# A metaformer kernel on eight cores: Filter's spectra read through GpSimd's queue, Project's norm chain and the filter matrices' joins moved between stages

## The chip, the cores and the metric

One Trainium2 chip, all eight cores, one launch; no core talks to another. Each core has TensorE (PE; its weight loads are shown as PEld), VectorE (DVE), ScalarE (ACT), GpSimd (POOL) and SyncE (SP), which issues most DMAs. The metric is the time on the device, in microseconds (us), of the slowest core, as the median of several runs.

## The reference, cut to what matters

The input is x, (2, 32, 128, 128) in float32: two batches of 32 images. Two layers follow one another:

```
x = x + conv0(ln_c(x))         # spectral attention over the 32 images of a batch, projection, two spectral mixer convolutions
t = tokens(x);  t = t + stu(ln_t(t))     # causal convolution of 4096-step sequences with 16 filters, then matrices M_phi_plus, M_phi_minus, M_u
x = x + conv1(ln_c(x))         # upsample, filter, leaky relu, filter, downsample
t = tokens(x);  t = t + moe(ln_t(t))     # router, 8 experts, best two
```

In conv0, the projection's result is added to its input and normalised twice over each image, `attention = inorm(projd + xa)`, `an = inorm(attention)`; then `m = gelu(inorm(spec(an)) + skip)`, `m = inorm(spec(m)) + skip`, and the output is `inorm(m) + attention`. In the stu step the output at t is the sum over 16 filters k and lags s of phi[s, k] * u[t - s] times a 128 x 128 matrix per filter; the matrices are a weighed sum of four sets, each scaled by a root of sigma.

## The kernel before, in words

A core holds one batch's 32 images and owns 8 of them at the end. The program is a row of stages. Each is a block with a program written out by hand for every engine; they are kept in order by semaphores, and a stage ends when all five engines are through with it, in a barrier. The change touches three of them, on core 3 at these times in the span: Project (186 to 219 us), Mixer (219 to 387 us) and Filter (387 to some 618 us).

**Project** (`stage_project`) takes 32 images in 8 slots of four (`NS = 8`). PE makes the inverse transform of a slot in two steps, ACT copies between them (L1365), DVE adds the result to xa (L1320) and takes row statistics (L1324). The two norms of xa (`FirstNorms`) are worked out in halves of 16 images, as a chain over four engines. For the first half: DVE `squares` (L1124, after slot 3), PE `moments` (L1138, slot 5), DVE `fold` (L1146 to L1150), POOL `variance` (L1157, L1158), ACT `find_root` (L1165), DVE `invert` (L1169), POOL `finish` and `variance2` (L1174 to L1234), ACT `find_root2` (L1238), DVE `invert2` (L1242), POOL `finish2` (to L1252). Before the change `fold(0)` stands after slot 4's statistics, the roots in ACT's slots 6 and 7, and `invert2(0)` behind the last slot. The second half's chain runs at the beginning of Mixer.

Beside this, `StuMatrices` joins the filter matrices of half 1: ACT weighs eight 128 x 1024 tiles (`weigh`, L2022), odd ones are summed into mm and even ones into mp (`join_step`, L2044), each sum is scaled (`scale_sum`, L2058), then their sum and difference are taken (`join_end`, L2070 and L2076), ACT makes their high parts (`high`, L2027) and DVE their low parts (`split`, L2126). Before the change DVE ends Project with join_step 7, scale_sum 1 and join_step 4; POOL does join_step 6 and scale_sum 0 at Mixer's beginning, behind the second half's norm chain.

**Mixer** (`stage_mixer`) passes the 32 images twice through a spectral convolution in 16 slots of four (t = 0 to 15), and some 17 slots follow for norms, tokens and the spectra of blocks. In slot t PE makes the row transform of slot t, the column transform of t-1, and the two inverse steps of t-2 and t-3; ACT copies rows (L1712), columns (L1717) and results (L1721); DVE normalises its two images of slot t+2 (`norm_in`, L1561, for which from slot 4 on the second half's norms must be ready), multiplies with the filter (`multiply`, L1577, the first thing in a slot), takes statistics (L1553), and from slot 6 on adds the skips (L1585) and the attention (`attend`, L1568). From t = 7 on ACT also does the gelu of slot t+1 (L1745). DVE has `join_end` in slot 4 and `split` in slot 6, ACT has `high` in slot 5.

At Mixer's end the spectra of four parts are copied to xa, stored to DRAM (`store_spectra`, L1521, four DMAs of 1 MB) and the part that Filter's first group needs is read back by `load_first` (L1526, four DMAs of 64 KB for each part). All are on SP, the last read waits for the last store, and it is SP's last work in the stage.

**Filter** (`stage_stu_filter`) has 4 groups of 32 tiles. For each tile ACT and DVE split a filter tile t (loaded by SP, 153 KB, `load_t`, L2296, in a ring of 8) into a high part (L2367) and a low part (L2403); PE multiplies it with the group's spectra x in six passes into PSUM (L153 to L155), ACT and DVE copy that out as high and low (L2383, L2419), and PE mixes the tiles of the eight before with the matrices. The spectra of group g are 16 DMAs of 64 KB (`load_x`, L2288). SP issues them between the filter tiles: those of group 1 ahead of tile 16, those of groups 2 and 3 ahead of tiles 40 and 72. ACT and DVE split them (L2330, L2340), an eighth of them after each tile of a group's third block; ACT's first such step waits for all 16 DMAs. POOL has nothing to do in Filter.

Of the kernel before, what the change touches and what calls it, by code (L numbers as in the profile page):

```python
# [193 lines left out]
NS = NI // STEP  # L194
# [1019 lines left out]
class FirstNorms(PartNorm):  # L1214
# [20 lines left out]

    def find_root2(self, s, j):
        s.wait_ge(self.var2_ready, j + 1)
        s.activation(self.root2[:, self.part(j)], self.veps2[:, self.part(j)], ACT.Sqrt).then_inc(self.root2_ready, 1)  # L1238
# [20 lines left out]
def stage_project(k, att, mats, tables, first):  # L1259

    nc, a = k.nc, k.a
    with ExitStack() as ctx:
# [42 lines left out]
        def _(v):  # L1305
# [8 lines left out]
            for i in range(NS // 4):  # L1314
                for n in range(4):
                    s = 4 * i + n
                    xg = k.xa[:, images(s), :]
                    v.wait_ge(sk_added, s + 1)
# [9 lines left out]
                    if s == 4:  # L1328
                        first.fold(v, 0)
                    if s == 5:  # L1330
                        first.invert(v, 0)
                    if s % 2:
                        mats.join_step(v, 1, s)
            first.invert2(v, 0)
            first.squares(v, 1)
            mats.scale_sum(v, 1, 1)
            v.wait_ge(mats.added[2], 1)
            mats.join_step(v, 1, 4)
# [17 lines left out]
        def _(s):  # L1356
# [5 lines left out]
            def slot(t, u):  # L1362
# [5 lines left out]
                mats.weigh(s, 8 + t)  # L1368
                if t == 6:
                    first.find_root(s, 0)  # L1370
                if t == 7:
                    first.find_root2(s, 0)
                if t == 5:
                    s.wait_ge(taps_done, 1)
                    s.activation(upc[:, :], ps_k[0:TAPS, 0, 0:WU], ACT.Copy).then_inc(taps_copied, 1)
# [4 lines left out]

            s.wait_ge(dc_added, 3)
# [65 lines left out]
def stage_mixer(k, mats, tables, first, stu):  # L1447
# [7 lines left out]
    with ExitStack() as ctx:  # L1455
# [39 lines left out]
        x_stored = [k.sem(f"s7_x{n}_stored") for n in range(2)]  # L1495
# [3 lines left out]
        def _(sp):  # L1499
# [23 lines left out]
            def load_first(j):  # L1523
                sp.wait_ge(x_stored[j % 2], 16 * (j // 2 + 1))
                for n in range(4 * j, 4 * j + 4):
                    sp.dma_start(stu.x_first[8 * n:8 * n + 8, :, :, :].rearrange("p q s d -> p q (s d)"), some_spectra(a, 0, n))                      .then_inc(stu.x_first_loaded, 16)  # L1526
# [13 lines left out]
            load_first(3)  # L1540

        @block.vector
        def _(v):
# [81 lines left out]
            for t in range(SLOTS):  # L1625
# [38 lines left out]
                if 6 <= t < NS + 6:  # L1664
                    attend(t - 6)
                if t == 4:
                    mats.join_end(v, 1)
                if t == 6:
                    mats.split(v, 1)
                    v.wait_ge(dft_high, 1)  # L1670
                    v.tensor_tensor(dft[1][:, :], dft_raw[:, :], dft[0][:, :].bitcast(F32), ALU.subtract).then_inc(dft_ready, 1)
# [11 lines left out]
        def _(p):  # L1683
# [4 lines left out]
            first.finish2(p, link, 1)  # L1688
            mats.join_step(p, 1, 6)
# [18 lines left out]
        def _(s_):  # L1708
# [65 lines left out]
            for t in range(SLOTS):  # L1774
# [22 lines left out]
                if t == 5:  # L1797
                    mats.high(s_, 1)
# [77 lines left out]
class Stu:  # L1876


    def __init__(self, k, ctx):
        pair = lambda name, n: tuple(k.sb(f"stu_{name}_{part}", [128, n, 128], F32R, ctx=ctx) for part in ("high", "low"))  # L1880
        self.mask = k.sb("stu_mask", [128, OWN], ctx=ctx)
        self.x_first = k.sb("stu_x_first", [128, QG, 2, HW], ctx=ctx)
        self.x_first_loaded = k.nc.alloc_semaphore("stu_x_first_loaded")
        self.mats = StuMatrices(k, ctx, self)
        self.me = pair("me", NK)
        self.mo = pair("mo", NK - 1)

# [363 lines left out]
def stage_stu_filter(k, stu, late):  # L2251
# [7 lines left out]
    with ExitStack() as ctx:  # L2259
# [23 lines left out]
        def _(sp):  # L2283
            def load_x(g):
                if g >= 2:
                    sp.wait_ge(filt_done, 2 * QG * NC * (g - 1))
                for n in range(16):
                    sp.dma_start(xq[8 * n:8 * n + 8, g % 2, :, :, :].rearrange("p q s d -> p q (s d)"), some_spectra(a, g, n))\  # L2288
                      .then_inc(xq_loaded[g % 2], 16)

# [10 lines left out]
            for m in range(RING):  # L2301
                load_t(m)
            sp.dma_start(inv[:, :], a["block_idft"]).then_inc(inv_loaded, 16)
            for m in range(RING, TILES):
                if m == 2 * RING:
                    load_x(1)
                if m % (QG * NC) == RING and RING < m < 3 * QG * NC:
                    load_x(m // (QG * NC) + 1)
# [9 lines left out]
            for n in range(3):  # L2318
                sp.wait_ge(late.loaded[n], 16)

# [685 lines left out]
```

## Time and profile before

| | |
|---|---|
| time, median of 3 runs | 743.0 us (741.89 to 744.18) |
| the profiled execution's own time | 741.07 us |
| its spans, cores 0 to 7 | 734.5, 738.1, 736.0, 739.3, 731.1, 738.1, 733.9, 738.8 us |
| granted TensorE clock, cores 0 to 7 | 0.852 to 0.861 |
| busy on core 3: PE, DVE, ACT, POOL | 537.2, 499.8, 366.1, 186.8 us (73, 68, 50, 25%) |
| of these in Filter, 388 to 605 us: PE, DVE, ACT, POOL | 203.8, 164.8, 156.5, 0.0 us |
| 186 to 219 us (Project): PE, DVE, ACT, POOL | 20.2, 19.3, 22.6, 13.8 us |

Spans run from the first to the last instruction of a core; the execution's time lies 1.8 us above the longest span. The last two rows are busy times in a stretch of the span: in Filter PE is busy for 94% of the stretch, while in Project no engine is busy for more than 70%. Where a row of the trace ends in brackets, they hold the idle time of the engine just before it, and what ended it. Rows of a timeline merge instructions that follow one another (x2, x4), and one duration then covers them all. A DMA's row on SPq is its issue alone; the transfer comes after.

### The profile page before, as it was taken

The page shows a single profiled execution, that of the slowest core. Times are in us where ns is not written, and L with a number is a line of the kernel's source. Part 1 is how long each engine was busy: PE and PEld are TensorE (multiplying, and loading weights), DVE is VectorE, ACT ScalarE, POOL GpSimd, SP SyncE. Part 2 cuts the span into 40 slices and gives each one's busy share as a digit, 9 for nine tenths or more (in the row PEclk, how much of TensorE's full clock was granted, in tenths as well). Part 3 has the DMA queues.
Part 4 walks back from the last instruction along what each step waited for, and adds up shares of the span by engine and source line. Part 5 has one row for each costly group of instructions (what it writes and reads, how often), then busy time and mean ns, then how long its engine had stood idle before and what let it go on. Part 6 is the DMA issues. An engine that isn't in the chain of part 4 may idle for free. (4 is left out here: it accounts for less than half of the span.)

```text
span 739.3 us, 9432 instructions; the slowest of 8 cores (731.1 to 739.3 us)
## 1 busy us (share of the span) xinstructions
PE 537.2 (73%) x2943; PEld 399.8 (54%) x2943; DVE 499.8 (68%) x1327; ACT 366.1 (50%) x816; POOL 186.8 (25%) x310
## 2 busy tenths in 40 slices
PE   0774638991837868621727898999999992999784
PEld 0552312220516656411526797998998982777672
DVE  5969789995564688688418786887877826322168
ACT  1354115430845778407437675876877842220034
POOL 1385467974344133335100000000000000000016
PEclk9987587997877999855557999999999995999958
DMA  6796487249620000004754435334334243000000
GB/s 169 224 236 214 108 190 175 58 101 187 190 69 0 1 1 1 0 0 114 206 193 153 135 99 140 92 100 149 96 99 147 79 77 96 1 0 1 0 1 29
DMA packets 78548, 72.64 MB, mean 98 GB/s; under 512 B 12273, under 2 KB 73649, under 8 KB 76578
## 3 DMA queue, kind: packets, MB, share of 16 engines
q1 hardware_dynamic: 76690, 68.30, 34.6%
q10 hardware_dynamic: 1232, 1.64, 1.2%
q0 software_dynamic: 576, 2.10, 0.9%
q8 instruction: 24, 0.39, 0.3%
q14 instruction: 26, 0.21, 0.1%
HBM read 56.17 MB, written 14.40 MB: 95 GB/s over the span
## 5 line engine op out<-in xcount | busy, mean ns | idle before, releaser
L2419 DVE TENSOR_TENSOR s_w_low<-s_psw,s_w_high 128x288 fp32r<-128x288 f32 (+1 forms) x256 | 106.2, 447 | 19.9 <-ACT s_w_high L2383 19.7
L2383 ACT ACTIVATE s_w_high<-s_psw 128x288 fp32r<-128x288 f32 (+1 forms) x256 | 100.1, 406 | 28.7 <-PE s_psw L155 27.6
L153 PE MATMUL s_psw<-s_t_high,s_x_high 128*128 128x288 f32 (+1 forms) x256 | 76.9, 300 | 18.9 <-DVE s_t_low L2403 18.7
L154 PE MATMUL s_psw<-s_t_high,s_x_low 128*128 128x288 f32 (+1 forms) x256 | 76.0, 297 | 0.0
L2403 DVE TENSOR_TENSOR s_t_low<-s_t_low,s_t_high 128x306 fp32r<-128x306 f32 (+1 forms) x128 | 59.1, 462 | 24.9 <-ACT s_t_high L2367 24.8
L155 PE MATMUL s_psw<-s_t_low,s_x_high 128*128 128x288 f32 (+1 forms) x256 | 75.8, 296 | 0.0
L2367 ACT ACTIVATE s_t_high<-s_t_low 128x306 fp32r<-128x306 f32 (+1 forms) x128 | 57.4, 449 | 25.2 <-DMA s_t_low<-g_d 16.2
L2532 POOL MEMSET stu_me_low<- 128x24 f32 x4 | 0.3, 123 | 263.9 <-POOLq L2259 263.9
L153 PEld LDWEIGHTS s_psw<-s_t_high,s_x_high 128*128 128x128 f32 x256 | 49.4, 193 | 26.9 <-DVE s_t_low L2403 21.7
L154 PEld LDWEIGHTS s_psw<-s_t_high,s_x_low 128*128 128x128 f32 x256 | 49.5, 193 | 5.2
L155 PEld LDWEIGHTS s_psw<-s_t_low,s_x_high 128*128 128x128 f32 x256 | 49.5, 193 | 0.0
L153 PE MATMUL s_acc<-s_w_high,stu_me_high 128*128 128x512 f32 x72 | 29.3, 407 | 4.5 <-DVE s_w_low L2419 4.5
L1553 DVE BATCH_NORM_STATS2 st<-s_f 128x6 f32<-128x128 f32 x96 | 20.4, 277 | 15.1 <-ACT s_f L1721 15.1
L1821 PEld LDWEIGHTS s_psa<-s_rows,s_xg 128*128 128x128 f32 x128 | 18.4, 219 | 20.4 <-ACT s_xg L1745 13.6
L1821 PE MATMUL s_psa<-s_rows,s_xg 128*128 128x128 f32 x128 | 20.4, 311 | 11.5 <-ACT s_xg L1745 7.2
L155 PE MATMUL s_acc<-s_w_low,stu_me_high 128*128 128x512 f32 x72 | 28.7, 398 | 0.0
L154 PE MATMUL s_acc<-s_w_high,stu_me_low 128*128 128x512 f32 x72 | 28.7, 398 | 0.0
L2815 POOL TENSOR_TENSOR s_part_b<-s_kept,s_g 128x512 f32<-128x512 f32 x2 | 3.0, 1511 | 99.7 <-DVE s_g L2743 99.7
L153 PE MATMUL s_acc<-s_w_high,stu_mo_high 128*128 128x512 f32 x68 | 26.8, 394 | 0.0
L154 PE MATMUL s_acc<-s_w_high,stu_mo_low 128*128 128x512 f32 x68 | 26.8, 394 | 0.0
L155 PE MATMUL s_acc<-s_w_low,stu_mo_high 128*128 128x512 f32 x68 | 26.7, 393 | 0.0
L1402 PE MATMUL s_psb<-s_icols,s_z 128*128 128x128 f32 x64 | 10.4, 318 | 16.5 <-ACT s_z L1360 16.5
(466 smaller groups left out, 1503.2 us busy)
## 6 DMA issues: line engine op xcount, KB each, us to landing
s_t_low<-g_d SPq DMA_DIRECT2D x96, 153.0 KB
s_t_low<-g_d SPq DMA_DIRECT2D x32, 136.0 KB
xt_d<-xa SPq DMA_DIRECT2D x4, 1024.0 KB, 5.9
s_mload<-in_M_phi_plus SPq DMA_DIRECT2D x6, 512.0 KB, 9.1
s_mload<-in_M_phi_minus SPq DMA_DIRECT2D x6, 512.0 KB, 10.2
s_x_low<-xt_d SPq DMA_DIRECT2D x48, 64.0 KB
g_d<-big SPq DMA_DIRECT2D x2, 1120.0 KB, 8.0
acts<-in_x SPq DMA_DIRECT2D x4, 512.0 KB, 8.7
```

Source lines behind the costliest of these rows:

```text
L153: matmul(out, lhs[0], rhs[0], start=start, stop=False)
L154: matmul(out, lhs[1], rhs[0], start=False, stop=False)
L155: return matmul(out, lhs[0], rhs[1], start=False, stop=stop)
L1402: mm = pe.matmul(ps_b[:, u, j, :], z[:, u, j, :, :], icols[:, :], start=True, stop=True)
L1553: ins = v.bn_stats(st[:, one, :], x[:, one, :])
L1821: mm = pe.matmul(ps_a[:, t % 2, j, :], xg[:, t % 2, j, :], rows[:, :], start=True, stop=True)
L2367: act.activation(tf[0][:, m % RING, 0:width], raw[:, m % RING, 0:width], ACT.Copy).then_inc(t_high, 1)
L2383: act.activation(spread(w[0], n, q, s), bank(n, q, s), ACT.Copy).then_inc(w_high, 1)
L2403: v.tensor_tensor(tf[1][:, m % RING, 0:width], raw[:, m % RING, 0:width], tf[0][:, m % RING, 0:width].bitcast(F32), ALU.subtract).then_inc ...
L2419: v.tensor_tensor(spread(w[1], n, q, s), bank(n, q, s), spread(w[0], n, q, s).bitcast(F32), ALU.subtract)\
L2532: p.memset(t[..., edge].bitcast(F32), 0.0).then_inc(padded, 1)
L2815: p.tensor_tensor(part_b[:, j, :, :], kept[:, j, 1, :, :], g1[:, j, 4:8].unsqueeze(2).broadcast_to([128, 4, HW]), ALU.mult)\
```

## The change

In Project, `fold(0)` moves ahead of slot 4's wait for its matmul, `find_root(0)` to ACT's slot 5, `find_root2(0)` ahead of slot 7's weigh, and `invert2(0)` to slot 6. A Sqrt of one column (`try_root`) stands at the beginning of ACT's program, where the table for Sqrt is then loaded. join_step 7 and scale_sum 1 go to DVE's slots 3 and 4 of Mixer, join_step 4 to POOL in Mixer, ahead of join_step 6. `join_end`, `high` and `split` each go two slots on: to slots 6, 7 and 8. The last part's `load_first(3)` goes from Mixer's end to Filter, behind the first two filter tiles; and Filter's groups 1 to 3 are read by 48 DMAs on POOL's queue: group 1 once eight tiles are filtered, the others at the count at which SP issued them.

```diff
 # PROJECT, DVE
+                    if s == 4:
+                        first.fold(v, 0)
                     v.wait_ge(sk_added, s + 1)
                     v.wait_ge(out_done, 4 * i + (n + 1))
...
-                    if s == 4:
-                        first.fold(v, 0)
                     if s == 5:
                         first.invert(v, 0)
-                    if s % 2:
+                    if s == 6:
+                        first.invert2(v, 0)
+                    if s % 2 and s < NS - 1:
                         mats.join_step(v, 1, s)
-            first.invert2(v, 0)
             first.squares(v, 1)
-            mats.scale_sum(v, 1, 1)
-            v.wait_ge(mats.added[2], 1)
-            mats.join_step(v, 1, 4)
 # PROJECT, ACT
-                mats.weigh(s, 8 + t)
-                if t == 6:
-                    first.find_root(s, 0)
                 if t == 7:
                     first.find_root2(s, 0)
+                mats.weigh(s, 8 + t)
+                if t == 5:
+                    first.find_root(s, 0)
...
+            first.try_root(s, k)
             s.wait_ge(dc_added, 3)
 # MIXER
-            load_first(3)
 # MIXER, DVE
+                if t == 3:
+                    mats.join_step(v, 1, 7)
                 if t == 4:
+                    mats.scale_sum(v, 1, 1)
+                if t == 6:
                     mats.join_end(v, 1)
-                if t == 6:
+                if t == 8:
                     mats.split(v, 1)
 # MIXER, POOL
             first.finish2(p, link, 1)
+            mats.join_step(p, 1, 4)
             mats.join_step(p, 1, 6)
             mats.scale_sum(p, 1, 0)
 # MIXER, ACT
-                if t == 5:
+                if t == 7:
                     mats.high(s_, 1)
 # FILTER, SP
-            for m in range(RING):
+            for m in range(2):
+                load_t(m)
+            stu.load_first(sp, 3)
+            for m in range(2, RING):
                 load_t(m)
...
-                if m == 2 * RING:
-                    load_x(1)
-                if m % (QG * NC) == RING and RING < m < 3 * QG * NC:
-                    load_x(m // (QG * NC) + 1)
 # FILTER, POOL
+            def load_x(g):
+                if g >= 2:
+                    p.wait_ge(filt_done, 2 * QG * NC * (g - 1))
+                for n in range(16):
+                    p.dma_start(xq[8 * n:8 * n + 8, g % 2, :, :, :].rearrange("p q s d -> p q (s d)"), some_spectra(a, g, n))\
+                      .then_inc(xq_loaded[g % 2], 16)
+
+            p.wait_ge(filt_done, 2 * RING)
+            for g in range(1, NGROUPS):
+                load_x(g)
```

## Rows read from the trace of the kernel before

**Rows 1.** Spans of all cores: two of the eight.

```profile
core 3: 739.3 us, clock 0.856
core 7: 738.8 us, clock 0.852
```

**Rows 2.** Timeline, core 3, Project's end: start us, duration us, engine, line, operation.

```profile
206.12 1.28 ACT L1165 ACT_TABLE_LOAD   x1
...
207.66 0.25 DVE L1169 RECIPROCAL s_n_inv<-s_n_root 128x16 f32<-128x16 f32 x1 [2.23 <-ACT s_n_root L1165]
...
208.00 1.06 POOL L1174 TENSOR_TENSOR s_n_y<-s_n_inv 128x16 f32<-128x16 f32 x1 [3.38 <-DVE s_n_inv L1169]
...
211.81 0.22 ACT L1238 ACTIVATE s_n_root<-s_n_veps 128x16 f32<-128x16 f32 x1 [2.66 <-POOL s_n_veps L1234]
...
213.62 1.16 POOL L1174 TENSOR_TENSOR s_n_y<-s_n_inv 128x16 f32<-128x16 f32 x1 [1.84 <-DVE s_n_inv L1242]
...
218.02 0.33 POOL L1252 TENSOR_SCALAR s_n_cb<-s_n_y,norm_b 128x16 f32<-128x16 f32 x1
...
213.38 0.41 SPq L1301 DMA_DIRECT2D gd_d<-s_raw  x1
...
219.86 0.63 PE L1138 MATMUL s_psm<-st,ones 128*128 128x48 f32 x2 [10.57 <-PEq L252]
```

**Rows 3.** Timeline, core 3, Mixer's beginning, POOL and DVE.

```profile
230.88 0.21 POOL L1174 TENSOR_TENSOR s_n_y<-s_n_inv 128x16 f32<-128x16 f32 x1 [0.62 <-DVE s_n_inv L1242]
...
233.76 2.35 POOL L2044 TENSOR_TENSOR s_mp<-s_mp,s_mload 128x1024 f32<-128x1024 f32 x1
...
233.94 4.23 DVE L1561 TENSOR_SCALAR s_xg<-xa,s_n_cs,s_n_cb 128x128 f32<-128x128 f32 x2 [3.15 <-POOL s_n_cb L1252]
```

**Rows 4.** Timeline, core 3, Mixer's slots 5 to 9, ACT and DVE.

```profile
250.80 1.05 ACT L2027 ACTIVATE stu_me_high<-s_mload 128x1024 fp32r<-128x1024 f32 x1
...
257.89 1.21 DVE L2126 TENSOR_TENSOR stu_me_low<-s_mload,stu_me_high 128x1024 fp32r<-128x1024 f32 x1
...
260.90 0.74 DVE L1577 TENSOR_TENSOR s_z<-s_psx,s_w 128x256 f32<-128x256 f32 x2
...
262.87 0.58 ACT L1712 ACTIVATE s_yt<-s_psa 128x512 f32<-128x512 f32 x1
...
270.46 0.74 DVE L1577 TENSOR_TENSOR s_z<-s_psx,s_w 128x256 f32<-128x256 f32 x2
...
273.07 0.21 ACT L1165 ACTIVATE s_n_root<-s_n_veps 128x8 f32<-128x8 f32 x1
```

**Rows 5.** Timeline, core 3, from Mixer's end into Filter.

```profile
378.17 7.12 SPq L1526 DMA_DIRECT2D stu_x_first<-xt_d  x8
...
388.06 2.19 ACT L2371 ACTIVATE s_x_high<-stu_x_first 128x512 fp32r<-128x512 f32 x4 [10.30 <-DMA stu_x_first<-xt_d]
...
402.01 7.70 SPq L2288 DMA_DIRECT2D s_x_low<-xt_d  x16
...
415.66 0.46 ACT L2367 ACTIVATE s_t_high<-s_t_low 128x306 fp32r<-128x306 f32 x1 [4.23 <-DMA s_t_low<-g_d]
...
416.68 0.40 PE L153 MATMUL s_psw<-s_t_high,s_x_high 128*128 128x288 f32 x1 [1.32 <-DVE s_t_low L2403]
...
418.53 0.50 PE L153 MATMUL s_acc<-s_w_high,stu_me_high 128*128 128x512 f32 x1 [0.79 <-DVE s_w_low L2419]
...
418.46 0.46 ACT L2330 ACTIVATE s_x_high<-s_x_low 128x256 fp32r<-128x256 f32 x1
```

**Rows 6.** Waits, core 7, 380 to 610 us: us in total, times, longest.

```profile
PE s_psw L153 <- DVE s_t_low L2403: 16.4, 4, 14.2
...
PE s_acc L153 <- DVE s_w_low L2419: 3.2, 4, 0.8
```

**Rows 7.** Timeline, core 3, the first stage: DMAs of 512 KB issued by POOL.

```profile
44.55 1.15 POOL L2005 DMA_DIRECT2D s_mload<-in_M_phi_plus  x1
...
51.61 0.90 POOL L2005 DMA_DIRECT2D s_mload<-in_M_phi_plus  x1 [0.58 <-POOL s_mp L2044]
```

More of the change, by code:

```diff
@@ L1234, in variance2, with try_root @@
         p.tensor_scalar(self.veps2[:, g], self.y[:, g], 0.0, 1e-5, ALU.max, ALU.add).then_inc(self.var2_ready, 1)
+    def try_root(self, s, k):
+        s.activation(self.root[:, 0:1], k.ones[:, 0:1], ACT.Sqrt)
     def find_root2(self, s, j):
@@ L1494, in stage_mixer @@
         dft_done, x_copied = k.sem("s7_dft_done"), k.sem("s7_x_copied")
-        x_stored = [k.sem(f"s7_x{n}_stored") for n in range(2)]
+        x_stored = stu.xt_stored
         block = ctx.enter_context(nc.Block())
@@ L1523, in load_first @@
             def load_first(j):
-                sp.wait_ge(x_stored[j % 2], 16 * (j // 2 + 1))
-                for n in range(4 * j, 4 * j + 4):
-                    sp.dma_start(stu.x_first[8 * n:8 * n + 8, :, :, :].rearrange("p q s d -> p q (s d)"), some_spectra(a, 0, n))                      .then_inc(stu.x_first_loaded, 16)
+                stu.load_first(sp, j)
             for j in range(PARTS - 1):
@@ L1882, in __init__ @@
         self.x_first = k.sb("stu_x_first", [128, QG, 2, HW], ctx=ctx)
+        self.a = k.a
         self.x_first_loaded = k.nc.alloc_semaphore("stu_x_first_loaded")
+        self.xt_stored = [k.nc.alloc_semaphore(f"stu_xt{n}_stored") for n in range(2)]
         self.mats = StuMatrices(k, ctx, self)
@@ L1886, in __init__, with load_first @@
         self.mo = pair("mo", NK - 1)
+    def load_first(self, sp, j):
+        sp.wait_ge(self.xt_stored[j % 2], 16 * (j // 2 + 1))
+        for n in range(4 * j, 4 * j + 4):
+            sp.dma_start(self.x_first[8 * n:8 * n + 8, :, :, :].rearrange("p q s d -> p q (s d)"), some_spectra(self.a, 0, n))\
+              .then_inc(self.x_first_loaded, 16)
 class StuMatrices:
@@ L2283, in _ @@
         def _(sp):
[L2284 to L2289, printed above, removed]
             def load_t(m):
@@ L2319, in _ @@
                 sp.wait_ge(late.loaded[n], 16)
+        @block.gpsimd
+        def _(p):
+            def load_x(g):
[7 more added lines that the diff above has]
+                load_x(g)
         BAND_PARTS = [slice(2 * i, 2 * i + 2) for i in range(late.FIRST_PARTS)]
```

## The prediction, on record before the changed kernel was run

> **What bounds the kernel now.** I read the spans of the cores first. They lie within 8 us, and the time is that of the slowest. Core 3 has 739.3 us, but core 7 is only 0.5 us behind it, so a gain that core 3 alone has is worth 0.5 us [rows 1]. The timeline at each of the three seams of the change comes next, and then the waits of TensorE in Filter. The reader is to see two kinds of place. Project and Mixer are bound by chains over four engines: at Project's end PE has been idle for 10.57 us, because the stage ends with GpSimd's last small step at 218.02, 4.2 us behind SP's last store [rows 2]. Filter is bound by PE, which is idle there only in a handful of gaps, and these gaps are all that a change of loading can bring [rows 5, 6]. The profile shows no work from the end that would hide any of this: each stage ends in a barrier.
>
> **Project: the norm chain one slot sooner.** The Sqrt's table load of 1.28 us stands between ACT's weighing and the root, and DVE waits 2.23 us for that root [rows 2]. `try_root` puts the load where ACT waits for its first input, at no cost. With fold(0) first in slot 4 and the root in ACT's slot 5, the root is there before DVE has ended slot 5's statistics, so invert(0) comes at 207.66 - 2.0 = 205.7. From GpSimd's first step after it (208.00) to find_root2 (211.81) it is 3.8 us [rows 2]. In those, one small step takes 1.06 us instead of 0.21 [rows 2, 3], beside join_step 5, a 1024-wide addition on DVE, and it will again stand beside it. So root2 comes at 209.7 and invert2(0) at 210.1: DVE waits for it some 0.9 us ahead of slot 7, which costs nothing, as its slot 7 still ends by 212. finish2 ran from 213.62 to 218.35, 4.7 us, beside 1024-wide additions of DVE (its first step 1.16 us); the same chain without them, in Mixer, takes 233.76 - 230.88 = 2.9 us [rows 2, 3]. These additions leave the stage, so it ends at 213.0. What is late next is SP: its last store, issued at 213.38, waits for copies of ACT that stand behind find_root2 and a weigh; both are some 0.9 us sooner, so it ends its issue at 212.9. Its landing isn't in my rows; between nothing and the 2.8 us of a read (below) I take 1.5, as it is small. The stage then ends at 214.4 and not at 218.35: **4.0 us gained** (2.7 to 5.3).
>
> **Mixer: the joins.** On GpSimd join_step 4 (2.35 us) goes ahead of two more such steps, right behind the second half's chain. There DVE has two small operations, norm_in(4), that take 4.23 us instead of some 0.6: each of them sits out one 1024-wide GpSimd operation, first 2.35, then 1.9 [rows 3]. PE waits for them. Two DVE operations meet two GpSimd operations again, now 2.35 and 2.35, so this place costs 0.45 us more; the third falls on norm_in(5), for which PE has no use for some 5 us. By the Trainium skill's page SBUF — State Buffer, section Who interferes with whom, the pair of ports that the two engines share is an exclusive lock, held for a whole instruction. By that rule, the trace agrees: 2.35 and 1.9 add up to the 4.23. If the second DVE operation had to sit out both that are left, it would be 2.35 us: I keep that as the upper bound, 0 as the lower.
>
> join_step 7 and scale_sum 1 (1.2 us each, as the 1024-wide row of rows 4) go to DVE's slots 3 and 4, where DVE waits for PE and ACT; join_end leaves slot 4. That hides them. join_end (2.4), high (2.4: two of 1.05 and two small ones) and split (3.0) then stand two slots later, where gelu and skips are already running. I followed the slots with the durations of the rows:
> - Slot 6, without high ahead of it: the copy of rows and all behind it comes up to 2.4 us sooner, and join_end takes split's place. multiply(6) comes at 258.3, not at 260.90 [rows 4]: 2.6 us ahead.
> - Slot 7: high now stands between a root and copy_rows(8) (262.87), so 2.4 us of the 2.6 are given back.
> - Slot 8: split stands ahead of multiply(8), 270.46 [rows 4], which comes at 272.9: 2.4 us behind. The root behind it ran at 273.07, right behind a table load and 0.8 us after its input, so 1.65 us of them stay.
> From there on all slots are bound by the same loop of engines, and the 1.65 us are carried to the end. Lower bound 0 (all as well hidden as before), upper 2.4 + 2.4 + 3.0 = 7.8 (nothing hidden there, all hidden before). With the 0.45: **2.1 us lost**.
>
> **Filter's beginning.** SP leaves Mixer sooner, by the 3.3 us of its wait for the last store and the 1.9 of its last four issues (378.17, 7.12 us for eight, with that wait in them). But ACT's first work in Filter, at 388.06, waits 10.30 us for x_first, and not for a filter tile [rows 5]. The chain last store, its landing, four reads, 2.8 us to land is the same after the change, and now two filter tiles of 306 KB are queued ahead of the reads. PE's start is bound by that chain: I count 0, from 0.5 sooner (tiles 1 to 3 are there) to 1 later. "Stage begun sooner" brings nothing.
>
> **Filter's groups.** Before, 16 issues keep SP for 7.70 us and put 1 MB ahead of tile 16. ACT waits 4.23 us for that tile, PE loses 1.32 and then 0.79 us, 2.1 in all [rows 5]. The pattern comes back at groups 2 and 3. What the change can return on the core that decides is in core 7's waits: 16.4 - 14.2 = 2.2 us for filter tiles, without the start of the stage; and 3.2 less 0.8, the one gap at the first block's end that the loads don't cause, is 2.4 [rows 6]. **4.6 us gained**, if POOL brings the spectra in time.
>
> Does it? Group 1 is the tight one. POOL may begin when tile 7 is filtered, at about 401.5 (SP began at 402.01, behind a wait for the same count and one issue). The first split of group 1 ran at 418.46, and would without the stall come 2.1 us sooner; as PE lost 2.1 us in a stall of ACT of 4.23, another 2.1 late are hidden by the tiles ahead [rows 5]. So all 16 must have landed by about 418.5. A transfer takes 2.8 us after its issue (385.29 to 388.06) [rows 5]. With p us for each issue on POOL, the loss is 401.5 + 16 p + 2.8 - 418.5 = 16 p - 14.2. The trace has p for 512 KB: 0.90 and 1.15 us [rows 7]; SP's is 7.70 / 16 = 0.48 [rows 5]. A DMA of 64 KB on POOL isn't in it. I take 0.90, the nearer in kind, and the loss is 0.2 us. At 0.48 it is 0; at 1.15, 4.2. Groups 2 and 3 have twice the room and lose nothing below 1.5. Nothing else waits on POOL in this stage.
>
> Two pages of the Trainium skill bear on this. SBUF — State Buffer, Who interferes with whom, speaks against the move: descriptors made by GpSimd starve while DVE is in a two-port mode; but of additions with two inputs, which is what DVE does in Filter, it says that they hold only the reading side. By it alone p stays as it is, and no run here shows it. DMA: Bandwidth & Descriptors, section Issuing engines are not separate DMA queues, says that another issuing engine saves only the issuing time: that is the second rival.
>
> **The sum.** -4.0 + 2.1 - 4.6 + 0.2 = -6.3 us on core 7: 738.8 becomes 732.5. Core 3 has more gaps and ends below it. The longest span goes from 739.3 to 732.5, 6.8 us less; the profiled execution from 741.07 to 734.3, and the median, which lies 1.9 above it, from 743.0 to **736.2 us**.
>
> **Rivals.**
> - *Each POOL issue costs 1.15 us.* The first of two in a row did [rows 7]; that it moved eight times the bytes of an x load speaks against it. 4.0 us more than the forecast: 740.2.
> - *The transfers and not SP's issues are what delays tile 16.* The same megabyte goes to the same engines beside the filter tiles, only slower; tile 16 waited behind 1 MB of data, too. For it: ACT waited until 5.9 us after the end of SP's 16 issues. Against it: POOL hands the megabyte over in 14 us, not in 7.7. Then the 4.6 us shrink to about 1 while Mixer costs near 5, with little left of Project's 4: 742.5, no change.
> - *GpSimd is kept from making descriptions by DVE, and the kernel is slower.* In rows 2 a GpSimd step of 0.21 us takes 1.06 beside one addition of DVE with two inputs in SBUF; Filter's DVE does one of these for every tile (L2403). If POOL gets one issue through per tile of 1.49 us, the loss is 16 x 1.49 - 14.2 = 9.6 us in group 1: 736.0 + 9.6 = 745.6. It decides from p = 1.33 on, where the loss is the 7.0 us that all else brings. Against it: that step reads SBUF, and writing a description doesn't; the two issues in rows 7 ran beside a busy DVE, too.
>
> **How the numbers follow.** Forecast 0.58, with a range of its own of 732.5 to 739.5 (Project and Mixer at their nearer bounds); first rival 0.15; second 0.12; third 0.15. A measurement of this kernel can tell 0.3%, 2.2 us. Faster than 740.8: nearly all of the forecast, and over half of the first rival, 0.68. Slower than 745.2: most of the third rival and a Mixer at its upper bound, 0.15. The rest, 0.17, is the same. The range of 8 in 10 is 731.5 to 743.5: it holds the forecast, the first two rivals, and leaves the third out above.
>
> **What would show it.** In the profile after: Project's last GpSimd step 5 us sooner, the stage's end 4.0 us sooner, and SP's store as the last to land. norm_in(4) at 4.7 us for its two. multiply(8) 2.4 us later against multiply(0) than before. ACT's first wait in Filter still for x_first. 16 DMAs on POOL of 0.9 us, no wait of ACT for tile 16, and of DVE's first x split a short one or none. I am wrong if POOL's issues are over 1.3 us, if PE's gaps at group changes remain, or if Mixer takes more than 5 us more.

## The result, and the profile after

The change makes the kernel 0.39% faster: the ratio of the times is 0.9961, with a 95% interval of 0.9946 to 0.9977, and the medians of twenty runs each are 741.92 and 738.49 us. The forecast was 736.2. It has the sign, and the range holds the time, but the gain is 3.4 us where the forecast names 6.8, and most of the missing half has one place. That 738.49 lies only 2.3 from 736.2 is in part luck: the forecast started from 743.0, the median of three runs, and twenty have 741.92. In some executions the cores of one die show a lower granted clock and the time is some per cent longer (762.48 us in one of the twenty before); the ratios and the mean spans below leave these out.

The profiled execution of the changed kernel took 741.47 us, no less than the 741.07 of before. The view of the cores tells why this number alone misleads:

```profile
core 0: 726.6 us, clock 0.866
...
core 3: 735.4 us, clock 0.855
core 4: 739.7 us, clock 0.861
...
core 7: 733.2 us, clock 0.867
```

Core 7 has won 5.6 us against [rows 1], core 3 has won 3.9, and core 4, which had 731.1 before, has lost 8.6. Which core is last, and by how much, changes from one execution to the next. I therefore compare the mean over the eight cores, and cut it into stages by TensorE's timeline: Project from its first matmul of the second half (`s_psb<-s_icols,s_z`), Mixer from its first `s_psm<-st,ones`, Filter from its first `s_psw<-s_t_high`, and the rest from the first transpose of `s_y`.

| mean of 8 cores, us | Project | Mixer | Filter | rest | span |
|---|---|---|---|---|---|
| before | 34.0 | 170.4 | 208.5 | 134.7 | 736.2 |
| after | 29.6 | 173.0 | 207.5 | 134.0 | 732.6 |
| forecast, from the sum | -4.0 | +2.1 | -4.6 + 0.2 | 0 | -6.3 |

Project and Mixer did what the prediction said. Filter gave 1.0 and not 4.4. The 0.7 of the rest, which the change doesn't touch, shows how far one profile can be trusted.

**Project's end.** The timeline of core 3 after (start, duration, engine, line, operation):

```profile
209.18 0.22 ACT L1241 ACTIVATE s_n_root<-s_n_veps 128x16 f32<-128x16 f32 x1 [2.29 <-POOL s_n_veps L1234]
...
212.36 0.33 POOL L1255 TENSOR_SCALAR s_n_cb<-s_n_y,norm_b 128x16 f32<-128x16 f32 x1
...
211.79 0.41 SPq L1304 DMA_DIRECT2D gd_d<-s_raw  x1
215.09 0.48 SPq L1502 DMA_DIRECT2D s_dft_raw<-in_segment_dft  x1
...
215.29 0.64 PE L1138 MATMUL s_psm<-st,ones 128*128 128x48 f32 x2 [7.22 <-PEq L252]
```

In [rows 2] GpSimd's last step ended at 218.35; now it ends at 212.69, 5.7 us sooner. SP's store is the one that is late next, as predicted: issued by 212.20, and SP's queue then waits for it (us in total, times, longest):

```profile
SPq L1265 <- DMA gd_d<-s_raw: 1.4, 1, 1.4
```

That ends at 213.6, and the first issue of the next stage comes 1.5 us later; before, it came 1.3 us behind GpSimd's last step. PE's idle time before Mixer fell from 10.57 to 7.22.

**Mixer.** Core 3 again, DVE and ACT. Lines 1560 and 1576 are `norm_in` and `multiply`, 2040 is `high`, 2139 is `split`:

```profile
227.97 4.67 DVE L1560 TENSOR_SCALAR s_xg<-xa,s_n_cs,s_n_cb 128x128 f32<-128x128 f32 x2 [3.14 <-POOL s_n_cb L1255]
...
233.22 1.64 DVE L1560 TENSOR_SCALAR s_xg<-xa,s_n_cs,s_n_cb 128x128 f32<-128x128 f32 x2
...
255.86 0.75 DVE L1576 TENSOR_TENSOR s_z<-s_psx,s_w 128x256 f32<-128x256 f32 x2
...
263.55 1.21 DVE L2139 TENSOR_TENSOR stu_me_low<-s_mload,stu_me_high 128x1024 fp32r<-128x1024 f32 x1
...
266.56 0.74 DVE L1576 TENSOR_TENSOR s_z<-s_psx,s_w 128x256 f32<-128x256 f32 x2
```

norm_in(4) is at 4.67, against 4.23 in [rows 3]. The distance from multiply(7) to multiply(8) is 10.7 us here; on the mean of the cores it went from 5.6 to 10.7, after multiply(7) had come 2.4 us sooner against multiply(0). What is left at multiply(8) is 2.7, and 2.0 at multiply(15).

**Filter.** Core 7: two rows of its timeline, two of its waits (us in total, times, longest), and the busy time of the engines in two stretches, where the last three columns are the granted clock, the busy share of the DMA engines, and GB/s:

```profile
388.04 2.19 ACT L2389 ACTIVATE s_x_high<-stu_x_first 128x512 fp32r<-128x512 f32 x4 [12.93 <-DMA stu_x_first<-xt_d]
400.99 9.01 POOL L2332 DMA_DIRECT2D s_x_low<-xt_d  x16 [47.38 <-PE s_psw L155]
...
PE s_psw L153 <- DVE s_t_low L2421: 18.5, 3, 17.2
ACT s_t_high L2385 <- DMA s_t_low<-g_d: 13.9, 10, 2.3
...
405.00:407.00 2.00, 2.00 (x15) 1.87 (x14) 1.76 (x5) 1.34 (x5) 2.00 (x5) 1.00 0.85 127
407.00:409.00 2.00, 2.00 (x14) 1.82 (x13) 1.50 (x5) 1.66 (x5) 2.00 (x5) 1.00 0.99 139
```

GpSimd hands over an x load in 9.01 / 16 = 0.56 us. ACT's waits for filter tiles are shorter than the 4.23 in [rows 5], but they are still there, ten of them, with 13.9 us in all, where this core had seven with 12.5 us before. In the last row the DMA engines are busy to 0.99 and move 139 GB/s. The page has the same in its queues: the x loads are 2304 packets more and 3.2 MB more on the software queue (0.9% of the DMA engines' time before, with 576 packets).

```profile
q1 hardware_dynamic: 73234, 65.15, 33.5%
q0 software_dynamic: 2880, 5.26, 3.5%
```

### The profile page after: what moved, and what is told of

The parts are those of the page before. It is cut to its first block and busy times, and to the rows that moved or that the text cites. A ratio compares the mean times of both kernels' runs of the same rounds, so it can differ in the third digit from the quotient of the medians.

```text
span 739.7 us, 9432 instructions; the slowest of 8 cores (726.6 to 739.7 us)
## 1 busy us (share of the span) xinstructions
PE 536.5 (73%) x2943; PEld 401.3 (54%) x2943; DVE 500.0 (68%) x1326; ACT 365.4 (49%) x817; POOL 214.8 (29%) x359
## 3 DMA queue, kind: packets, MB, share of 16 engines
q10 hardware_dynamic: 1232, 1.64, 1.2%
## 5 line engine op out<-in xcount | busy, mean ns | idle before, releaser
L2332 POOL DMA_DIRECT2D s_x_low<-xt_d x48 | 26.8, 566 | 122.3 <-PE s_psw L155 122.3
L153 PE MATMUL s_acc<-s_w_high,stu_me_high 128*128 128x512 f32 x72 | 29.2, 406 | 4.7 <-DVE s_w_low L2437 4.7
L154 PE MATMUL s_acc<-s_w_high,stu_me_low 128*128 128x512 f32 x72 | 28.9, 401 | 0.0
```

Source lines behind the costliest of these rows:

```text
L153: matmul(out, lhs[0], rhs[0], start=start, stop=False)
L154: matmul(out, lhs[1], rhs[0], start=False, stop=False)
```

## The experiments

Each run stood beside the kernel before on the same chip, and its ratio is taken there. e1 to e4, e5 to e8, and e9 to e12 were on three different chips, on which the kernel before has mean spans of 734.9, 734.7 and 734.6 us; in the table it has the first. "Span" is the mean over the eight cores and over the kernel's timed runs, 4 to 25 of them (its standard error is 0.2 to 0.6 us); the stages are from the one profile, and "even" and "odd" are the means of cores 0, 2, 4, 6 and of 1, 3, 5, 7. The x loads are the spectra of Filter's groups 1 to 3.

| kernel | ratio, 95% interval | span | Project | Mixer | Filter, even / odd |
|---|---|---|---|---|---|
| before | 1 | 734.9 | 34.0 | 170.4 | 206.2 / 210.8 |
| after | 0.9961 (0.9946, 0.9977) | 732.4 | 29.6 | 173.0 | 207.5 / 207.5 |
| e1 Project and Mixer alone | 0.9965 (0.9939, 0.9992) | 732.2 | 29.7 | 171.8 | 205.9 / 210.6 |
| e2 x on GpSimd alone | 1.0002 (0.9982, 1.0022) | 735.9 | 34.0 | 171.0 | 208.6 / 208.6 |
| e3 after, x back on SP | 0.9995 (0.9971, 1.0018) | 734.0 | 28.9 | 172.8 | 206.5 / 208.3 |
| e4 x spread on SP | 0.9889 (0.9863, 0.9915) | 728.8 | 29.8 | 173.2 | 203.2 / 202.9 |
| e5 x by pairs on GpSimd | 1.0034 (1.0009, 1.0059) | 738.3 | 29.7 | 172.9 | 211.9 / 212.1 |
| e6 e4 and a short burst | 1.0069 (1.0046, 1.0092) | 736.3 | 29.2 | 172.7 | 205.0 / 218.3 |
| e7 e4, high and split late | 0.9841 (0.9812, 0.9870) | 723.3 | 29.0 | 167.5 | 204.4 / 202.2 |
| e8 e4, all joins late | 0.9752 (0.9725, 0.9778) | 717.0 | 29.6 | 162.1 | 203.0 / 202.7 |
| e9 x as 8 DMAs, SP | 0.9888 (0.9841, 0.9936) | 727.5 | 29.5 | 173.2 | 202.1 / 203.7 |
| e10 x as 8 DMAs, GpSimd | 0.9893 (0.9854, 0.9932) | 727.2 | 29.4 | 173.0 | 202.1 / 202.6 |
| e11 e4, old norm chain | 0.9902 (0.9866, 0.9938) | 728.8 | 30.6 | 172.9 | 202.6 / 202.2 |
| e12 e8 and e10 | 0.9778 (0.9734, 0.9822) | 717.9 | 29.3 | 162.2 | 202.6 / 202.5 |

**e1, e2, e3: one part each.** e1 is the kernel after with Filter's loads and `load_first(3)` as before; e2 is the kernel before with only this:

```diff
-                if m == 2 * RING:
-                    load_x(1)
...
+            p.wait_ge(filt_done, 2 * RING)
+            for g in range(1, NGROUPS):
+                load_x(g)
```

e3 is the kernel after with that undone.

> Only Project's and Mixer's edits of the change; Filter loads as before (x on SP in one go, the last quarter of the first spectra still in Mixer). Read by the mean over the eight cores of each stage, which was 34.0, 170.4, 208.5 us before and 29.6, 173.0, 207.5 after (Project's second half, Mixer, Filter). Theory A (the three parts are independent, each as in the trace of after): 29.6, 173.0, 208.5, so a mean span of 736.2 - 4.4 + 2.6 = 734.4, 1.8 below before, and after's Filter part is worth 1.0. Theory B (Mixer's +2.6 is partly the moved reads at its end): Mixer 172 or less here.

> Only the x loads moved to GpSimd's queue; all else as before. Theory A (SP's 16 issues were the stall, GpSimd's 0.56 us each are not in the way): Filter 4 us shorter, 204.5 on the mean of cores, and no wait of ACT for a tile beside the x loads. Theory B (the transfers are the stall: the megabyte takes the DMA engines from the filter tiles whichever engine hands it over): Filter 207.5, 1.0 shorter, with ACT's waits for tiles moved from behind the x issues into the time in which they are under way, mean span 735.2.

> The kernel after, with the x loads back on SP in one go; the last quarter of the first spectra stays in Filter's queue. Tells what beginning the stage sooner is worth by itself. Prediction's theory (nothing: the chain store, landing, reads bounds it): Filter 208.5 and Mixer 173.0, as in the kernel with only the first two parts. Rival (all of the 1.0 is this part): Filter 207.5.

e1 has the whole gain of the change: 0.9965, and a span of 732.2 against 732.4 for after. e2 has none of it: by its interval its time can't be told from that before, its span is 1.0 longer, and its Filter 208.6, a little worse than theory B had it. So the move to GpSimd's queue, for which the prediction counted 4.4 us, brought nothing.

Of e3 the two readings differ. In the profiles, e3 against e1 has Filter 0.9 shorter and Mixer 1.0 longer, and the two stages together take 380.1 us in e1 and 380.2 in e3: the border between the stages has moved, and the time hasn't. Theory B of e1 is right about Mixer. The timed runs have e3 1.8 us above e1, with a standard error of 0.5. So beginning Filter sooner gives nothing, as predicted, and costs between 0 and 1.8 us while x is on SP; where, one profile doesn't show. With x on GpSimd as well, it is back at e1's time.

What e2 did change is the kind of cores that suffer. Before, and in e1, odd cores need 4.6 us more in Filter than even ones; with x on GpSimd they need the same. The timeline of SP's queue has the reason, in cores 0 and 1 of the kernel before:

```profile
403.57 5.72 SPq L2288 DMA_DIRECT2D s_x_low<-xt_d  x16
...
402.47 7.70 SPq L2288 DMA_DIRECT2D s_x_low<-xt_d  x16
```

An issue of 64 KB over eight partitions costs SP 0.36 us on all even cores and 0.48 on all odd ones. Three times 2.0 us more of issuing come with 4.6 us more of Filter. In e3, whose SP has the same issues, its one profile has a difference of only 1.8 us; but the timed runs, which weigh more, have the mean span of the odd cores above that of the even ones by 4.6 us before, 5.0 in e1 and 5.3 in e3, by 0.6 in after and 2.1 in e2, and 1.0 below it in e4 (standard errors 0.3 to 0.8).

**e4, e5: the same loads, spaced, on either queue.** e4:

```diff
             for m in range(RING, TILES):
                 load_t(m)
+                g, i = m // (QG * NC) + 1, m % (QG * NC) - 8
+                if g < NGROUPS and 0 <= i < 8:
+                    for n in range(2 * i, 2 * i + 2):
+                        load_x(g, n)
```

e5 leaves them on GpSimd, with a wait for the end of the same tile ahead of each pair:

```diff
                 for n in range(16):
+                    if n % 2 == 0:
+                        p.wait_ge(filt_done, 2 * (QG * NC * (g - 1) + n // 2) + 2)
                     p.dma_start(...)
```

> The kernel after, with the x loads on SP, two behind each of eight filter tiles, not sixteen in one go. Issues take SP 0.5 us each, so no tile is held for more than 1 us. Theory A (issues are the stall): Filter 204.5. Theory B (bytes in a burst are the stall): spreading them over 13 us takes the burst away too: Filter 205 to 206, below the 207.5 of after, whose 16 issues are out in 9 us and whose DMA share rose to 0.82 at 143 GB/s. Theory C (GpSimd's and SP's handing over cost the same and the bytes must in any case pass): 207.5, no difference from after. Mean span by A or B 730.5 to 731, by C 732.6.

> The kernel after, with the x loads still on GpSimd's queue, but two behind the end of each of eight filter tiles instead of sixteen in a row. Theory A (the engine matters: transfers that GpSimd hands over take more of the DMA engines, share 0.82 at 143 GB/s, so tiles starve beside them): Filter stays near the 207.5 of after, mean over cores. Theory B (the burst matters, not the engine): Filter near the 203.0 of the kernel with the same spacing on SP, within 1.

e4 makes Filter 203.0, 4.5 below after, on both kinds of core, and the kernel 1.1% faster than before. This is the gain that the prediction looked for: against before, Filter is 7.9 us shorter on odd cores and 3.0 on even ones, 5.5 in the mean, and against e3, from which e4 differs in nothing but the spacing, 4.4 in the mean. With two loads behind each tile, SP issues a pair in 1.07 us on core 1 and no tile stands behind more than one pair.

e5 misses both of its theories: 212.0, and slower than before. Its pairs may go from tile 0 on, and the first goes at 395.66 on core 7, where after began at 400.99. GpSimd soon sends them with no pause (5.54 us for the last ten), so they aren't as evenly spaced as I meant it to be. But e4 may hand over each pair at the same tile, on the other queue, and loses nothing. Of TensorE's 932 matmuls with `s_t_high` or into `s_acc`, the first 64 take 21.6 us in e5 and 16.9 in e4, on the mean of the cores. The packets of the filter tiles (1224 or 1088 bytes each) tell what happens. This is the mean time that one took, in the 12 us from the first x issue of a group, over all cores and the three groups:

| kernel | before | e3 | e4 | e9 | e10 | after | e2 | e5 |
|---|---|---|---|---|---|---|---|---|
| ns for a tile's packet | 62 | 62 | 72 | 62 | 62 | 105 | 108 | 123 |

Beside the 64-KB loads on GpSimd's queue they take 1.7 to 2 times as long, so the tiles land late; in the kernels that aren't in the table it is 62 to 72 ns. That e5 loses more by it than after (137 ns in group 1, against 96) is, as I read it, because the ring of tiles isn't yet filled ahead when its loads begin; no run tests that by itself.

**e6: issues without their bytes.** e4, with each load cut in two. The first eighth (8 KB) goes out in a burst at the old place:

```diff
+                if m == 2 * RING or m % (QG * NC) == RING and RING < m < 3 * QG * NC:
+                    for n in range(16):
+                        load_x(1 if m == 2 * RING else m // (QG * NC) + 1, n, 0, 1)
                 load_t(m)
```

> The kernel with the x loads spread on SP, each load cut in two: the first eighth of its bytes (8 KB) goes out in a burst of sixteen issues ahead of tile 16 (and of tiles 40 and 72), as all of it did before, the rest stays spread. SP is kept by 16 issues again, with 128 KB and not 1 MB behind them. The prediction's theory (SP's 7.7 us of issuing delay tile 16 and cost PE 2.1 us each time): Filter back to 207 or more. Rival (the megabyte in one go delays it): Filter 203 to 204.5.

The burst of cores 1 and 2, together with the pair ahead of it, and two stretches of core 1 in it:

```profile
407.12 8.52 SPq L2299 DMA_DIRECT2D s_x_low<-xt_d  x18
...
402.21 6.26 SPq L2299 DMA_DIRECT2D s_x_low<-xt_d  x18
...
411.00:413.00 2.00, 2.00 (x13) 1.78 (x12) 1.21 (x3) 1.01 (x3) 0.00 (x0) 1.00 0.25 15
413.00:415.00 2.00, 2.00 (x12) 1.75 (x12) 0.00 (x0) 0.00 (x0) 0.00 (x0) 1.00 0.27 18
```

128 KB in a burst cost as much issuing as the megabyte. The DMA engines move 15 to 18 GB/s, and in the second stretch ACT and DVE have no tile to work on: here nothing but SP's issuing holds tile 16. Filter is 218.3 on odd cores, 15.4 above e4, and 205.0 on even ones, 1.8 above. That is the prediction's theory and not its rival, as far as SP's part goes. The size doesn't carry over to the kernel before, as e6 has twice as many issues in a group, and on odd cores the spread ones already fill SP: a tile's issue and a pair are 1.74 us there, 1.51 on even cores, and TensorE takes 203.0 / 128 = 1.6 us for a tile in e4.

**e9, e10: the same bytes in half the DMAs.** At the old place, in one go, but by rows of all 128 partitions:

```diff
-                for n in range(16):
-                    sp.dma_start(xq[8 * n:8 * n + 8, g % 2, :, :, :]...
+                for q in range(QG):
+                    sp.dma_start(xq[:, g % 2, q, :, :]...
```

> The kernel after with x on SP again and in one go, at the old place, but as eight DMAs of 128 KB over all partitions, not sixteen of 64 KB. The same megabyte, in rows of 1 KB as before, half the issues. Theory A (what delays tile 16 is the time in which SP issues nothing else: 5.7 us on even cores, 7.7 on odd ones, for which the Filter of before is 3.0 and 7.9 us longer than that with spread issues): at 0.5 to 0.6 us each, the price of a tile's issue, SP is kept 4.4 us, and Filter is 203 to 205 on both kinds of core. Theory B (the megabyte in one go delays it): 207 or more on all.

> The same eight DMAs, on GpSimd's queue, else the kernel after. There the x transfers took 87 us of DMA engine time for each MB and SP's queue 52. Theory C (that is a price by DMA, of handing over and of its small packets: 16 of 48 packets of each load are small): with half the DMAs the share of the software queue falls by a third or more, and Filter from 207.5 to 204 to 206. Theory D (a price by byte or by row): share the same and Filter 207 to 208.

Both are as good as e4. e9 also says that the megabyte in one go delays nothing by itself, and theory B of e9 falls. The stretches during the loads show what else has changed. First e3 on core 1 (x on SP, sixteen DMAs), then e9 on core 1, then e10 on core 7:

```profile
403.00:405.00 2.00, 2.00 (x14) 1.83 (x13) 1.51 (x5) 1.66 (x5) 0.00 (x0) 1.00 0.51 164
405.00:407.00 2.00, 2.00 (x14) 1.78 (x13) 1.75 (x5) 1.66 (x5) 0.00 (x0) 1.00 0.55 149
```

```profile
404.00:406.00 2.00, 2.00 (x14) 1.83 (x13) 1.60 (x6) 1.16 (x3) 0.00 (x0) 1.00 0.94 267
406.00:408.00 2.00, 2.00 (x15) 1.87 (x14) 1.69 (x5) 1.41 (x4) 0.00 (x0) 1.00 0.98 252
```

```profile
402.00:404.00 2.00, 2.00 (x12) 1.78 (x13) 1.59 (x5) 0.70 (x2) 2.00 (x5) 1.00 0.84 202
404.00:406.00 2.00, 2.00 (x14) 1.82 (x13) 1.76 (x6) 1.61 (x5) 0.58 (x2) 1.00 0.94 273
```

On SP's queue, sixteen loads over eight partitions don't bring the DMA engines above a share of 0.56 in any stretch of 2 us that I read (cores 0 and 1 before, core 1 of e3); the eight over all partitions bring them to 0.98, at 252 GB/s. The Trainium skill's page DMA: Bandwidth & Descriptors, section Why a DMA increments its semaphore by 16 and not by 1, has a rule for this: the number of DMA engines that one DMA uses is the largest, up to 16, that divides the size of the slowest dimension on both sides. By that rule a load over eight partitions runs on eight of the sixteen engines; the trace agrees, with 0.56 against 0.98. By the same rule the filter tiles run on eight as well, although they fill 128 partitions, since `load_t` reads them from an address pattern whose slowest dimension is 8. The traces agree here too: beside its data each tile has eight packets of 4 bytes, and each x load on SP's queue has eight before and 16 in e9. On cores 0 and 1 before the share stays at 0.49 to 0.56 while both kinds are under way, as it would if tiles and x shared the same eight engines.

On GpSimd's queue the price falls as well. The queues of core 3, from 400 to 520 us, in after and in e10 (packets, MB, share of the 16 engines):

```profile
q0 software_dynamic: 2304, 3.16, 14.4%
```

```profile
q0 software_dynamic: 1152, 3.15, 10.2%
```

Packets halved with the DMAs, and the time fell by three tenths: theory C, a bit short of the third. (Of a load's 48 packets 32 are small, and not 16 as I had it: in after each load has 16 of 4096 bytes, 16 of 16 and 16 of 4, in e10 32 of 4096 and 16 of 4. Both have 16 packets of 4 bytes, so on GpSimd's queue the width is not what differs.) What matters for Filter is what becomes of the tiles. SP's queue, which carries them, on core 3 from 402 to 414 us, in after and in e10:

```profile
q1 hardware_dynamic: 602, 0.69, 33.2%
...
q1 hardware_dynamic: 1124, 1.30, 36.7%
```

That is 92 us of engine time for each MB of tiles in after and 54 in e10. Of the x loads themselves, by 0.144 x 120 us x 16 / 3.16 MB, a MB took 87 us in after and 62 in e10; on SP's queue a MB of tiles and x took 51 to 55 before. Filter fell further than I had it, to 202.3. Why the 64-KB loads slow their neighbours and the 128-KB ones don't, no run shows.

Two things thus changed together in e9: SP is kept for 4.97 us (0.62 for one issue) and not 5.7 or 7.7, and the loads use all engines. On even cores, 0.7 us less issuing three times is 2.1 us, and Filter went from 206.5 in e3 to 202.1. But e3's 206.5 holds one core with 212.0, whose granted clock was low for a while; the other three have 204.6, and 2.5 us is near what the issues explain. So whether the width has a part in the stall of before stays open, since no run has sixteen issues over all partitions.

**e7, e8: Mixer.** e7 moves `high` to ACT's slot 20 and `split` behind DVE's last work; e8 does this with all that is left of the matrices:

```diff
-            mats.join_step(p, 1, 4)
-            mats.join_step(p, 1, 6)
-            mats.scale_sum(p, 1, 0)
...
+                if t == 30:
+                    for j in (4, 6, 7):
+                        mats.join_step(v, 1, j)
+                    for c in range(2):
+                        mats.scale_sum(v, 1, c)
...
+            mats.join_end(v, 1)
+            mats.split(v, 1)
```

> The kernel with x spread on SP, and in Mixer high moved from ACT's slot 7 to slot 20, where ACT waits 5.7 us, and split from DVE's slot 8 to the end of its stage, where DVE is idle for 17 us. The prediction's account of Mixer (high costs 2.4 us in slot 7, split 2.4 in slot 8, of which 1.65 net stay against before): from multiply(7) to multiply(8) 10.7 us shrink by 4.8 to 5.9, and Mixer from 173.2 to 168.4 to 169.2. Rival (they stand in idle time and the 2.6 us come from the port contention at norm_in(4) and (5) and from elsewhere): Mixer stays above 172.

> As the one before, and all the rest of the matrix work of the second half too: join_step 4, 6 and both scale_sums off GpSimd and with join_step 7 into DVE's slot 30, where it waits 6.1 us, join_end and split behind DVE's last work, high behind ACT's. Nothing of it is left beside norm_in(4) and norm_in(5), which took 4.67 and 1.64 us for two operations each against 0.6. If these waits for GpSimd's port are on PE's path, as the prediction has it: multiply(2) to multiply(0) 3 to 5 us shorter than the 12.2 of after, and Mixer 164 to 167. Rival (PE has other work there, or root2's chain sets norm_in(4)): Mixer the same as without this step, and up to 1.5 longer if the tail doesn't hide join_end, high and split.

e7: multiply(7) to multiply(8) goes from 10.7 to 5.8 us, and Mixer from 173.2 to 167.5, a bit more than the two were priced at. e8: Mixer is 162.1. On core 3 norm_in(4) and norm_in(5) now read:

```profile
232.28 0.60 DVE L1560 TENSOR_SCALAR s_xg<-xa,s_n_cs,s_n_cb 128x128 f32<-128x128 f32 x2 [3.15 <-POOL s_n_cb L1255]
...
233.93 0.60 DVE L1560 TENSOR_SCALAR s_xg<-xa,s_n_cs,s_n_cb 128x128 f32<-128x128 f32 x2 [0.39 <-issue]
```

4.67 and 1.64 have become 0.60 each, and multiply(2) stands 8.1 us behind multiply(0), not 12.2. Mixer's end hides all of the joins, as ACT and DVE wait there for the last store and the reads of x_first: ACT still waits 12.3 us for them on core 3.

**e11: the joins without the sooner chain.** e4, with fold, invert, invert2 and both roots in their old slots and without `try_root`.

> The kernel with x spread on SP and with the joins in Mixer, but Project's norm chain in its old slots and without try_root: fold behind slot 4's statistics, find_root in slot 6 behind weigh, invert2 behind the loop. The prediction's steps (the chain one slot sooner is worth 2.0 to 2.3, the last finish free of 1024-wide additions 1.8): Project 31.7 to 32.2, against 34.0 before and 29.9 with both. Rival (the joins alone are what ended the stage late): 29.9 to 30.5. Other rival (without the sooner chain the joins bring nothing): 33.5 or more.

Project is 30.6. It lies between my 31.7 and the first rival's 30.5, nearer the rival. The joins alone bring 3.4 us, and the chain one slot sooner 1.2 more (the eleven kernels with both have 28.9 to 29.8, mean 29.4).

**e12: both findings.** e10's loads and e8's joins, else the kernel after.

> The two findings together: x on GpSimd's queue as eight DMAs for each group, and all of the second half's matrix work at Mixer's end, else the kernel after. If the stages add (Project 29.5, Mixer 162.1, Filter 202.3, the rest 134.0, as measured one by one), the mean span is some 16 us below that before, and the time near 723, 0.974 of before. If Mixer's end now collides with Filter's beginning (high, split and the barrier behind them), Filter starts later: Mixer 164 or more and 725 or above.

Its stages add as expected, with Filter at 202.5: a span of 717.9, against 734.8 for the runs of before beside it, and 723.79 us against 741.47. Its interval and e8's overlap, so the two can't be told apart. e8 is 2.5% faster than the kernel before, clear of 2%; e12 is 2.2% faster, with an interval from 1.8 to 2.7. Both beat after as well. They differ only in how x is loaded, spread on SP or wide on GpSimd, and Filter takes 202.8 and 202.5: one cure of the stall is as good as the other.

## Why the prediction was right in part, step by step

- **Project, -4.0: right in the sum (-4.4), wrong in the split.** The prediction names 2.0 for the sooner chain and 1.8 for a finish2 free of large additions. e11 gives 1.2 and 3.4. The working doesn't name that join_step 7, on DVE, stood ahead of the reciprocal between root2 and finish2, though its dates let that wait go: GpSimd waited 1.84 us for it in [rows 2], and 0.62 in after and in e11, where the addition is gone. And the sooner chain can't bring its 2.0, as SP's last store is late next. Its landing, taken as 1.5, took 1.4; the issue ended at 212.20 and not at 212.9.
- **Mixer, +2.1: right.** norm_in(4) at 4.67 (4.7 predicted), multiply(8) 2.7 later against multiply(0) (2.4 predicted, and 0.45 from norm_in), 2.0 left at the last slot. Mixer alone, in e1, is 1.4 longer; the other 1.2 of the 2.6 came with the moved reads and were given back by Filter.
- **Filter's beginning, 0: right.** ACT's first wait is still for x_first, which ends at 388.04 on core 7. e1 and e3 have the same sum of the two stages.
- **Filter's groups, -4.6: this step failed.** Its first half holds: sixteen issues in one go do keep tile 16 back (e6), and the stall costs about the 4.6 us read from core 7's waits in [rows 6], or more: 4.4 us in the mean of the cores from e3 to e4, 5.5 from before to e4, and 8.0 on core 7 (210.0 against 202.0). Part of it isn't in the waits at all, but in the clock behind them: on core 7 before, TensorE was busy for 8.85 and 9.22 us of the stretches 400 to 410 and 410 to 420, and the granted clock of the next is 0.83, a part of it at 1.2 GHz and not 2.4. Between 410 and 590 us it fell like this on five cores before, on two in after, and on none in e4. The second half doesn't hold: "4.6 us gained, if POOL brings the spectra in time". I priced GpSimd's queue by one thing, when x has landed, 16 p - 14.2. x was in time: p is 0.56, nearer SP's 0.48 than the 0.90 that I chose, which left room for a landing of 5.6 us (the median on the page of after) and not 2.8. What I left out is what these transfers do to the tiles that are loaded at the same time. They take 1.6 times the engine time for each byte, a tile's packet beside them takes 105 ns and not 62, and ACT's waits for tiles stay at 13.9 us on core 7 (12.5 before, 7.7 in e4, 3.1 in e10). The stall of SP went, and 4.5 us came back in pieces (after 207.5, e4 203.0).
- **The second rival** gave the size that Filter had: its gain "shrinks to about 1". It said that the same megabyte in other hands costs the same. That isn't the mechanism: e6 stalls with an eighth of it, and e9 doesn't stall with all of it. For it I quoted the Trainium skill's page DMA: Bandwidth & Descriptors, section Issuing engines are not separate DMA queues, by which another issuing engine saves only the time of issuing. Here it also has a price of its own: e2 saves 5.7 or 7.7 us of SP's issuing three times and gains nothing.
- **The other two rivals** fall: an issue on GpSimd costs neither 1.15 us nor one tile of DVE's. Beside a DVE that was busy for 1.5 to 2.0 of every 2 us, 16 issues took 9.01 us.
- **From core 7 to the time: not as worked out.** The prediction let the longest span fall by 6.8 and carried that to the median. In the timed runs the mean span fell by 2.5 and the longest by 3.5 (740.7 to 737.2), with before as it ran beside e1 to e4. The slowest core is another one each time. Core 3 shows how a core gets there. In after, TensorE loses 3.0 us there between 410 and 420, and the granted clock is 0.84 in that stretch and 0.82 in the next: part of both at 1.2 and not 2.4 GHz, and its Filter is 211.3, 3.8 above the mean.

```profile
410.00:420.00 10.00, 7.00 (x35) 6.04 (x35) 4.25 (x12) 3.83 (x11) 0.00 (x0) 0.84 0.58 133
420.00:430.00 10.00, 10.00 (x52) 9.08 (x51) 8.64 (x23) 8.14 (x23) 0.00 (x0) 0.82 0.28 87
```

## What to carry to other kernels

A transfer has three prices: the time in which its issuer issues nothing else, the DMA engines' time that it takes from the transfers beside it, and its landing. Before you move one to another queue, work out all three, and first try to give it fewer issues and a slowest dimension of 16 or a multiple of it on both sides (128 partitions on one side weren't enough for the filter tiles), or to spread it between the loads that must not wait. Work that nobody needs in its stage belongs behind the stage's last critical work, where the timeline shows all engines waiting for a store, and not in slots where a loop is already full.

## What the runs showed of the hardware that I had not expected

- The price of an issue on SP depends on the core: 5.71 to 5.77 us for sixteen on even cores and 7.69 to 7.71 on odd ones, for groups 1 and 2 in before and in e3 (group 3 has 5.83 to 6.34 and 7.70 to 8.15). That of a filter tile, over 128 partitions, is 0.59 on both.
- Sixteen loads of 64 KB over eight partitions on SP's queue kept the DMA engines' share at 0.56 or below; eight of 128 KB over all partitions took it to 0.98. A filter tile over 128 partitions, read by a pattern with 8 as its slowest dimension, has eight packets of 4 bytes, as those sixteen loads have, and the wide ones have 16.
- GpSimd's queue took 87 us of engine time for each MB in DMAs of 64 KB, 62 in DMAs of 128 KB; SP's took 51 to 55. A packet of a filter tile took 105 ns beside the first kind and 62 beside the second.
- Two small DVE operations beside GpSimd's 1024-wide additions took 4.67 us, and 0.60 without them (after and e8).
